# Reordering TensorE and ScalarE work around the first attention's softmax in a four-block transformer kernel

## The chip, the cores and the metric

One core of a Trainium2 chip. The time is the device time of one execution, in microseconds (us), taken as the median over executions.

## What is computed

The input is cut into 16 by 16 patches (25 per image, 32 images, so 800 tokens of 192 channels). Four residual blocks follow, each closed by a layer normalization: the linear attention of block 0, a mixture of eight experts, a differential attention, and an attention with adapters. The change lies in block 0 only. Cut to what matters, in the reference's own names:

```
q = (x @ Wq)   -> 2 heads of 24 columns, all 8 output heads share them in two sets
kv = (x @ Wkv) -> 8 heads of keys k (scaled by 24 ** -0.5) and of values v
attn = softmax(einsum('bghnd,bghne->bghde', k, v), axis=-1)     # 24 x 24 per image and head
out  = einsum('bghde,bgne->bghnd', attn, q)
h    = layernorm(x + out @ Wproj + bproj)
```

The softmax is not over tokens: it is over the last axis of a 24 by 24 product of keys and values per image and head, and the queries are then multiplied by it.

## The kernel before, in words

Each engine (TensorE `pe`, ScalarE `act`, VectorE `dve`, GpSimd `pool`, SyncE `sp`) has an instruction list written out by hand, and runs it strictly in that order. Semaphores order the engines against each other, and `wait_ge(s, n)` holds an engine, with all that stands behind it in its list, until the semaphore has reached n. There is no planner: what is late on one engine is decided by the position in its list and by its waits.

Block 0's attention is staged like this.

- `queries(n)` (L694) makes the queries of one half of the tokens, n = 0, 1, into PSUM banks 6 and 7. They are copied to `q0` in two shares: ScalarE's `q0_out(n)` (L1190, semaphore `q0_act`) and VectorE's `q0_out(n)` (L1471, semaphore `q0_dve`).
- `keys_values(g)` and `keys_by_values(g)` (L701, L721) make keys, values and their products for eight groups of four images, g = 0 to 7. ScalarE and VectorE copy keys and values out (`kv_out`). The products of two groups make one round r, in PSUM bank r, r = 0 to 3.
- VectorE's `shift0(r)` (L1478) takes off the row's maximum and writes `s0` (semaphore `s0_shifted`). ScalarE's `exp0(r)` (L1197) makes `e0` of it (`s0_exp`). `s0` and `e0` have two buffers, r % 2, and they lie in the memory of `h_tok` and `x_tok`, by which names the profile shows them. VectorE's `norm0(r)` (L1486) sums and takes the reciprocal. The weighting of `e0` into `a0` is GpSimd's for rounds 0 to 2 (L512 to L519, `a0_ready`) and VectorE's for round 3 (L1495 to L1498, `a0_last`).
- `turn_a0(r)` (L732) transposes `a0` in four matmuls into bank 4 or 5. ScalarE's `a0T_out(r)` (L1203) copies the result to `a0T` (`a0T_done`). `by_queries(r)` (L746) multiplies it with the queries into bank 6 or 7 for r = 0, 1 and bank 0 or 1 for r = 2, 3. Its first call also waits for both shares of both `q0_out`.
- `o0_out(half)` of ScalarE (L1207) and the loop at L1534 of VectorE copy the result of rounds 0 and 1 (half 0) and of rounds 2 and 3 (half 1) to `o0`.
- `residual(t)` (L760) puts the block's own input into the accumulating banks 2 to 5 for the seven token tiles t, and `project0(t)` (L767) adds the output projection to it. The tiles 0 to 3 lie in banks 2 and 3, which rounds 2 and 3 of the softmax have used before.

The layer normalization, the routing of the experts and all else follow from `project0`.

The lists around the change, before it. TensorE, after the last group (L787 to L800): `turn_a0(0)`, `turn_a0(1)`, `by_queries(0)`, `by_queries(1)`, `turn_a0(2)`, `residual(0..3)`, `turn_a0(3)`, `by_queries(2)`, `by_queries(3)`, `residual(4..6)`, and then `project0(0..6)`. ScalarE (L1229 to L1239): `kv_out(6)`, `kv_out(7)`, `exp0(2)`, `q0_out(1)`, `a0T_out(0)`, `a0T_out(1)`, `exp0(3)`, `a0T_out(2)`, `o0_out(0)`, `a0T_out(3)`, `o0_out(1)`. VectorE (L1520 to L1524), which the change does not touch: `kv_out(7)`, `norm0(2)`, `q0_out(1)`, `shift0(3)`, `norm0(3)`, and then its copies to `o0`. ScalarE's copies all go through one helper, so that the profile shows them as L1142.

A small piece that a sentence can't say is the wait that stands in front of the first multiplication by the queries:

```
pe.wait_ge(a0T_done, r + 1)
if r == 0:
    pe.wait_ge(q0_act, 2)
    pe.wait_ge(q0_dve, 2)
```

Of the kernel before, what the change touches and what calls it, by code (L numbers as in the profile page):

```python
# [73 lines left out]
def rows(t):  # L74
    return min(128, T - 128 * t)
# [7 lines left out]
def build(nc, io):  # L83
    with ExitStack() as ctx:
# [3 lines left out]
        def sem(name):  # L88
            return ctx.enter_context(nc.semaphore(name))

        ps = ctx.enter_context(nc.psum_tensor("ps", [128, 8, 512], F32))


        consts = sb("consts", [128, sum(w for _, w in CONSTS)])
        w0a, w0b = (sb(n, [r, sum(w for _, w in cols)]) for n, r, cols in (("w0a", 128, W0A), ("w0b", CB + 1, W0B)))
        w1a, w1b = (sb(n, [r, sum(w for _, w in cols)]) for n, r, cols in (("w1a", 128, W1A), ("w1b", 104, W1B)))

        def col(pack, cols, name, r0=0, r1=None):
# [166 lines left out]
        inv_ready, a0_ready, a0_last = sem("inv_ready"), sem("a0_ready"), sem("a0_last")  # L265
# [31 lines left out]
        def wait(eng, s, value):  # L297

            if not isinstance(value, int) or value > 0:
                eng.wait_ge(s, value)  # L300
# [4 lines left out]
        def tok_bank(first, t):  # L305

            return ps[0:rows(t), first + t // 2, (t % 2) * C:(t % 2) * C + C]
# [331 lines left out]
        def _(pe):  # L639
# [92 lines left out]
            def turn_a0(r):  # L732

                if r < 3:
                    pe.wait_ge(a0_ready, r + 1)
                else:
                    pe.wait_ge(a0_last, 1)
                pe.wait_ge(kv_act, G)
                pe.wait_ge(kv_dve, G)
                wait(pe, a0T_done, r - 1)  # L740
                for j in range(4):
                    mm = pe.transpose(ps[:, 4 + r % 2, 128 * j:128 * j + 128],
                                      a0[:, r % 2, j // 2, 2 * (j % 2):2 * (j % 2) + 2, :, :], ident)
                mm.then_inc(a0T_ready, 1)

            def by_queries(r):  # L746
# [5 lines that stand above are left out]
                if r == 2:  # L752
                    pe.wait_ge(s0_shifted, 4)
                for j in range(4):
                    mm = pe.matmul(ps[:, O0_BANK[r // 2] + r % 2, 4 * N * j:4 * N * j + 4 * N], a0T[:, 4 * r + j, :],
                                   q0[:, :, :, 4 * r + j, :].rearrange("p a b t -> p (a b) t"), start=True, stop=True)
                if r % 2:
                    mm.then_inc(o0_ready, 1)

            def residual(t):  # L760

                n, cols = rows(t), slice(128 * t, 128 * t + rows(t))
                out = tok_bank(2, t)
                pe.matmul(out[:, 0:CA], xpa[:, cols], ident, start=(t % 2 == 0), stop=False, skip_group_check=True)
                pe.matmul(out[:, CA:C], xpb[0:CB + 1, cols], ident[0:CB + 1, 0:CB], start=False, stop=False, skip_group_check=True)
# [19 lines left out]
            keys_by_values(G - 1)  # L785
            pe.wait_ge(const_in, 16)
            turn_a0(0)  # L787
            turn_a0(1)
            by_queries(0)
            by_queries(1)  # L790
            turn_a0(2)
            pe.wait_ge(s0_shifted, 4)
            for t in range(4):
                residual(t)
            turn_a0(3)
            by_queries(2)
            by_queries(3)
            pe.wait_ge(a0T_done, 4)
            for t in range(4, TT):
# [340 lines left out]
        def _(act):  # L1140
            def copy(out, in_):
                return act.activation(out, in_, ACT.Copy)  # L1142
# [38 lines left out]
            def kv_out(g):  # L1181

                act.wait_ge(kv_ready, g + 1)
                if g >= 4:
                    act.wait_ge(s0_ready, g - 3)
                for i in range(3):
                    copy(*values0(g, i))
                copy(*keys0(g, 0, 96)).then_inc(kv_act, 1)

            def q0_out(n):  # L1190

                act.wait_ge(q0_ready, n + 1)
                for quad in (0, 2):
                    ins = copy(*queries_out(quad, n))
                ins.then_inc(q0_act, 1)

            def exp0(r):  # L1197

                act.wait_ge(s0_shifted, r + 1)
                wait(act, a0_ready, r - 1)  # L1200
                act.activation(e0[:, r % 2], s0[:, r % 2], ACT.Exp, scale=D0 ** -0.5).then_inc(s0_exp, 1)

            def a0T_out(r):  # L1203
                act.wait_ge(a0T_ready, r + 1)
                copy(a0T[:, 4 * r:4 * r + 4, :], ps[:, 4 + r % 2, :]).then_inc(a0T_done, 1)
# [17 lines left out]
            for g in range(4):  # L1223
                kv_out(g)
            exp0(0)
            kv_out(4)
            kv_out(5)
            exp0(1)
            kv_out(6)  # L1229
            kv_out(7)  # L1230
            exp0(2)
            q0_out(1)
            a0T_out(0)
            a0T_out(1)
            exp0(3)
            a0T_out(2)
# [652 lines left out]
```

## Time and profile before

| | |
|---|---|
| time, three runs | 321.22, 322.69 and 319.92 us, median 321.22 |
| the profiled execution | 321.22 us, of which the profile's span is 319.4 us |
| TensorE busy (matmul) | 288.5 us, 90% of the span |
| VectorE, ScalarE, GpSimd busy | 159.8, 105.7, 119.5 us |
| mean granted TensorE clock | 0.973 of full |

The span runs from the first to the last instruction. The 1.82 us between span and time lie outside the instructions. A busy TensorE is not a TensorE at its peak, since some of its matmuls are fillers that keep the clock up (the helper `keep_busy`, L644) and since the end of each matmul is modelled.

### The profile page before, as it was taken

What the parts mean: (1) busy time and instruction counts of PE and PEld (TensorE: products, weight loads), DVE (VectorE), ACT (ScalarE), POOL (GpSimd) and SP (SyncE); (2) the same over time, 40 slices, a digit from 0 to 9 for tenths busy, and PEclk for the clock granted to TensorE, in tenths of its full rate; (3) what the DMA queues carried; (4) which work ended last, traced back from release to release, by engine and by line L of the source; (5) the groups of instructions that cost most, each with busy time, mean ns of one, the idle gap of its engine ahead of it and who ended that gap; (6) DMA issues with size and microseconds to landing.
All of it is one profiled execution on the core that took longest, in us unless ns stands there. A gap on an engine that the chain in (4) does not pass through costs nothing.

```text
span 319.4 us, 6656 instructions
## 1 busy us (share of the span) xinstructions
PE 288.5 (90%) x2638; PEld 241.1 (75%) x2638; DVE 159.8 (50%) x471; ACT 105.7 (33%) x252; POOL 119.5 (37%) x182
## 2 busy tenths in 40 slices
PE   8969989796999999999999888877989899999991
PEld 8936788556999899999999448855757765767780
DVE  3887877681131201111110294677767747284765
ACT  5778683301211121221211006574313100772330
POOL 8771205914245544343322226515523200154211
PEclk9999999989999999999999999999589999999997
DMA  7999402002577789998960500000000000000002
GB/s 255 382 317 326 129 0 79 0 2 63 164 239 281 219 286 276 316 292 277 321 199 12 154 25 2 0 3 2 2 2 2 0 2 0 2 2 2 2 2 77
DMA packets 12033, 37.68 MB, mean 118 GB/s; under 512 B 1914, under 2 KB 5882, under 8 KB 11771
## 3 DMA queue, kind: packets, MB, share of 16 engines
q1 hardware_dynamic: 10083, 33.32, 31.9%
q0 software_dynamic: 1920, 3.93, 4.1%
q8 instruction: 21, 0.34, 0.5%
q14 instruction: 9, 0.07, 0.1%
HBM read 34.06 MB, written 3.19 MB: 117 GB/s over the span
## 4 chain that ended last, share of the span: by engine, by line
PE 69%; DVE 12%; issue 7%; DMA 4%; ACT 3%; POOL 3%; SPq 0%; POOLq 0%; DVEq 0%
PE ps L893 11%; PE ps L880 8%; PE ps L881 8%; PE ps L644 5%; PE ps L958 4%; PE ps L923 4%; PE ps L1072 3%; DMA xs<-x_rows,from_row 3%; PE ps L934 2%; PE ps L944 2%; PE ps L771 2%; PE ps L969 1%; PE ps L671 1%; DVE st L1732 1%; DVE s L1733 1%
## 5 line engine op out<-in xcount | busy, mean ns | idle before, releaser
L1681 DVE COPY ys<-ps 128x192 f32<-128x192 f32 x20 | 7.2, 358 | 79.7 <-PE ps L893 79.7
L1264 ACT ACTIVATE hid<-ps 128x768 f32<-128x768 f32 x20 | 16.2, 811 | 92.4 <-PE ps L881 92.4
L880 PE MATMUL ps<-xga,w1t 128*128 128x128 f32 x240 | 46.4, 274 | 0.0
L881 PE MATMUL ps<-xgb,w1u 65*128 65x128 f32 x240 | 46.4, 274 | 0.0
L893 PE MATMUL ps<-w1t,hid 128*128 128x192 f32 x240 | 42.2, 326 | 0.0
L558 POOL DMA_INDIRECT y_rows<-ys,to_row x20 | 19.8, 991 | 57.8 <-DVE ys L1681 57.5
L893 PEld LDWEIGHTS ps<-w1t,hid 128*128 128x128 f32 x240 | 38.6, 190 | 0.0
L644 PE MATMUL ps<-w1a,consts 128*128 128x384 f32 x92 | 36.8, 533 | 1.3 <-DVE h_tok L1553 1.3
L880 PEld LDWEIGHTS ps<-xga,w1t 128*128 128x128 f32 x240 | 36.3, 191 | 0.0
L881 PEld LDWEIGHTS ps<-xgb,w1u 65*128 65x128 f32 x240 | 36.3, 191 | 0.0
L597 POOL COPY v_bd<-v_f 32x192 f32<-32x192 f32 x64 | 22.1, 345 | 35.6 <-ACT v_f L1142 31.8
L525 POOL TENSOR_TENSOR rstd<-veps,neg_half 128x2 f32<-128x2 f32 (+1 forms) x16 | 10.6, 662 | 47.8 <-DVE veps L1569 47.8
L644 PEld LDWEIGHTS ps<-w1a,consts 128*128 128x128 f32 x92 | 17.8, 205 | 10.5 <-DVE h_tok L1553 1.9
L552 POOL DMA_INDIRECT xs<-x_rows,from_row x20 | 19.6, 981 | 12.6 <-DVE from_row L1655 6.8
L1732 DVE TENSOR_REDUCE st<-ps 128x24 f32<-128x600 f32 (+2 forms) x24 | 11.2, 467 | 23.9 <-PE ps L934 23.9
L958 PEld LDWEIGHTS ps<-p1T,v_bd 128*64 128x64 f32 x384 | 18.3, 147 | 3.1 <-issue 3.1
L958 PE MATMUL ps<-p1T,v_bd 128*64 128x25 f32 x384 | 20.0, 227 | 0.1
L1313 ACT ACTIVATE e<-s 128x600 f32<-128x600 f32 (+1 forms) x16 | 9.3, 580 | 31.3 <-DVE s L1733 31.3
L934 PEld LDWEIGHTS ps<-k_bd,qT 64*32 64x32 f32 x576 | 8.1, 111 | 10.7 <-issue 8.8
L606 POOL TENSOR_TENSOR p<-e 128x200 f32<-128x200 f32 x8 | 4.9, 609 | 25.9 <-DVE e L1747 20.1
L1305 ACT ACTIVATE k_bd<-ps,consts 128x400 f32<-128x400 f32 (+1 forms) x28 | 14.3, 595 | 0.5 <-PE ps L1016 0.4
L934 PE MATMUL ps<-k_bd,qT 64*32 64x100 f32 x576 | 11.8, 266 | 2.1 <-DVE k_bd L1694 1.1
(257 smaller groups left out, 570.1 us busy)
## 6 DMA issues: line engine op xcount, KB each, us to landing
w1t<-in_wt SPq DMA_DIRECT2D x20, 960.0 KB, 5.3
w1u<-in_wu SPq DMA_DIRECT2D x20, 240.0 KB, 6.5
pat<-in_pat SPq DMA_DIRECT2D x6, 496.0 KB, 5.9
w1a<-in_w1a SPq DMA_DIRECT2D x1, 1322.0 KB
y<-y_rows SPq DMA_DIRECT2D x6, 192.0 KB, 3.3
w1b<-in_w1b SPq DMA_DIRECT2D x1, 835.2 KB
x_rows<-x_tok SPq DMA_DIRECT2D x3, 192.0 KB, 2.0
out<-x_tok SPq DMA_DIRECT2D x6, 96.0 KB, 1.7
```

The costliest lines, as they stand in the source:

```text
L552: pool.indirect_dma_start(xs[:, b, :], None, io["x_rows"], bass.IndirectOffsetOnAxis(from_row[:, j:j + 1], 0)).then_inc(gathered[b], 16)
L558: pool.indirect_dma_start(io["y_rows"], bass.IndirectOffsetOnAxis(to_row[:, j:j + 1], 0), ys[:, b, :], None).then_inc(scattered[b], 16)
L597: pool.tensor_copy(dst, src).then_inc(v_placed, 1)
L644: pe.matmul(ps[:, bank, 0:width], ident, w1a[:, 0:width] if width > 128 else ident, start=True, stop=True)
L880: pe.matmul(out, w1t[:, b, 128 * k:128 * k + 128], xga[:, j % 2, :], start=True, stop=False)
L881: mm = pe.matmul(out, w1u[0:CB + 1, b, 128 * k:128 * k + 128], xgb[:, j % 2, :], start=False, stop=True)
L893: mm = pe.matmul(ps[:, Y_BANK[use % 2], 0:C], hid[:, j % 2, 128 * k:128 * k + 128], w1t[:, b, HID + C * k:HID + C * k + C], start=(k == 0) ...
L934: mm = pe.matmul(ps[32 * i:32 * i + 32, 2 * (g % 2) + bank, 4 * N * slot:4 * N * slot + 4 * N], qT[row:row + 64, stack, g // 4, at:at + 32 ...
L958: mm = pe.matmul(ps[rr:rr + 64, 5, at:at + N], v_bd[:, IG * g + i, b, :], p1T[:, g % 2, b, 32 * i:32 * i + N], start=True, stop=True)
L1264: act.activation(hid[:, j % 2, :], z, ACT.Relu).then_inc(hid_done, 1)
L1305: ins = act.activation(k_bd[0:m, stack, h, n * HALF:n * HALF + HALF], src, ACT.Copy, scale=head_mask1[0:m, h:h + 1])
L1732: link(dve.tensor_reduce(top2, src, AX.X, ALU.max))
```

## The change

Three edits, all in block 0.

1. TensorE's list. `by_queries(0)` now comes ahead of `turn_a0(1)`. The four residual tiles come ahead of `turn_a0(2)`, and `by_queries(2)` ahead of `turn_a0(3)`.
2. ScalarE's list. `exp0(2)` is moved behind `q0_out(1)` and `a0T_out(0)`.
3. `exp0(r)` no longer waits for `a0_ready` to reach r - 1, which had kept it off a buffer of `e0` that GpSimd was still reading. The copies of the transposed rounds that now stand ahead of it imply the same.

```
             keys_by_values(G - 1)
             pe.wait_ge(const_in, 16)
             turn_a0(0)
+            by_queries(0)
             turn_a0(1)
-            by_queries(0)
             by_queries(1)
-            turn_a0(2)
             pe.wait_ge(s0_shifted, 4)
             for t in range(4):
                 residual(t)
+            turn_a0(2)
+            by_queries(2)
             turn_a0(3)
-            by_queries(2)
             by_queries(3)
...
             def exp0(r):
 
                 act.wait_ge(s0_shifted, r + 1)
-                wait(act, a0_ready, r - 1)
                 act.activation(e0[:, r % 2], s0[:, r % 2], ACT.Exp, scale=D0 ** -0.5).then_inc(s0_exp, 1)
...
             exp0(1)
             kv_out(6)
             kv_out(7)
-            exp0(2)
             q0_out(1)
             a0T_out(0)
+            exp0(2)
             a0T_out(1)
             exp0(3)
             a0T_out(2)
```

## Rows read from the trace of the kernel before

**Rows 1.** The page, part 1: busy time, share and instructions of each engine.

```profile
PE 288.5 (90%) x2638; PEld 241.1 (75%) x2638; DVE 159.8 (50%) x471; ACT 105.7 (33%) x252; POOL 119.5 (37%) x182
```

**Rows 2.** The chain of waits that ended last, 36 to 51 us: start, length, what.

```profile
36.91 2.03 PE ps L755 x16
...
39.41 0.60 ACT a0T L1142
...
42.86 0.61 ACT a0T L1142
...
43.51 1.13 PE ps L755 x8
...
45.95 4.88 PE ps L771 x28
```

**Rows 3.** The timeline of ScalarE, 34 to 43 us: start, length, instruction, idle before.

```profile
34.42 0.51 ACT L1201 ACTIVATE x_tok<-h_tok 128x384 f32<-128x384 f32 x1
35.21 0.67 ACT L1142 ACTIVATE q<-ps 32x200 f32<-32x200 f32 x2 [0.27 <-PE ps L699]
36.26 1.09 ACT L1142 ACTIVATE a0T<-ps 128x512 f32<-128x512 f32 x2 [0.39 <-PE ps L742]
...
40.03 2.80 ACT L1142 ACTIVATE o<-ps 24x208 f32<-24x208 f32 x8
```

**Rows 4.** The timeline of VectorE, 34 to 40 us.

```profile
34.97 0.55 DVE L1488 TENSOR_REDUCE st<-x_tok 128x16 f32<-128x384 f32 x1 [0.28 <-ACT x_tok L1201]
...
35.84 0.75 DVE L1475 COPY q<-ps 32x200 f32<-32x200 f32 x2
...
37.21 0.56 DVE L1484 TENSOR_TENSOR h_tok<-ps,st 128x384 f32<-128x384 f32 x1
38.36 0.55 DVE L1488 TENSOR_REDUCE st<-x_tok 128x16 f32<-128x384 f32 x1 [0.59 <-ACT x_tok L1201]
...
39.23 0.63 DVE L1497 TENSOR_TENSOR a<-x_tok,st 128x192 f32<-128x192 f32 x2
```

**Rows 5.** The timeline of TensorE, 35 to 42 us.

```profile
36.91 2.03 PE L755 MATMUL ps<-q,a0T 128*128 128x100 f32 x16 [0.25 <-ACT a0T L1142]
38.78 0.60 PE L742 MATMUL ps<-consts,a 128*128 128x128 f32 x4
39.21 0.39 PE L764 MATMUL ps<-consts,xpa 128*128 128x128 f32 x2
...
40.95 0.60 PE L742 MATMUL ps<-consts,a 128*128 128x128 f32 x4
41.39 1.03 PE L755 MATMUL ps<-q,a0T 128*128 128x100 f32 x8
```

**Rows 6.** The timeline of GpSimd, 36 to 38 us.

```profile
36.40 1.00 POOL L517 TENSOR_TENSOR a<-x_tok,st 128x192 f32<-128x192 f32 x2 [2.42 <-PE ps L742]
```

**Rows 7.** Windows: length, busy of each engine, then clock, DMA share, GB/s.

```profile
38.00:40.00 2.00, 2.00 (x21) 2.00 (x20) 1.57 (x5) 0.91 (x2) 0.00 (x0) 1.00 0.00 0
...
60.00:61.00 1.00, 0.00 (x0) 0.00 (x0) 0.89 (x5) 0.10 (x1) 0.94 (x2) 1.00 0.00 0
...
63.00:63.50 0.50, 0.50 (x2) 0.48 (x2) 0.43 (x3) 0.40 (x1) 0.50 (x1) 0.55 0.00 0
...
66.00:66.50 0.50, 0.50 (x2) 0.20 (x2) 0.50 (x2) 0.00 (x0) 0.00 (x0) 0.54 0.00 0
...
72.00:73.00 1.00, 0.00 (x0) 0.00 (x0) 0.00 (x0) 0.00 (x0) 0.90 (x1) 1.00 0.37 95
```

**Rows 8.** The timeline of TensorE, 221 to 238 us, the score matmuls of block 2.

```profile
221.35 0.85 PE L934 MATMUL ps<-k_bd,qT 64*32 64x100 f32 x48 [1.05 <-ACT qT L1142]
...
226.48 1.25 PE L934 MATMUL ps<-k_bd,qT 64*32 64x100 f32 x48
...
233.24 1.03 PE L934 MATMUL ps<-k_bd,qT 64*32 64x100 f32 x48
...
237.27 0.85 PE L934 MATMUL ps<-k_bd,qT 64*32 64x100 f32 x48
```

More of the change, by code:

```diff
@@ L787, in _ @@
             turn_a0(0)
+            by_queries(0)
             turn_a0(1)
-            by_queries(0)
             by_queries(1)
-            turn_a0(2)
             pe.wait_ge(s0_shifted, 4)
@@ L794, in _ @@
                 residual(t)
+            turn_a0(2)
+            by_queries(2)
             turn_a0(3)
-            by_queries(2)
             by_queries(3)
@@ L1199, in exp0 @@
                 act.wait_ge(s0_shifted, r + 1)
-                wait(act, a0_ready, r - 1)
                 act.activation(e0[:, r % 2], s0[:, r % 2], ACT.Exp, scale=D0 ** -0.5).then_inc(s0_exp, 1)
@@ L1230, in _ @@
             kv_out(7)
-            exp0(2)
             q0_out(1)
             a0T_out(0)
+            exp0(2)
             a0T_out(1)
```

## The prediction

> **What bounds the kernel now.** I read the page first. TensorE has matmuls in flight for 90% of the span and no other engine for more than 50% [rows 1]. That says who is probably late, but not in this stage, so the chain of waits between 36 and 51 us came next. The reader is to see there that the chain changes hands between two engines: TensorE multiplies by the queries, ScalarE copies a transposed round, copies the result of half 0, copies the next transposed round (42.86 us), and only then TensorE can multiply the last round by the queries, `by_queries(3)` at 43.51. From there TensorE runs on into the 28 matmuls of the projection at 45.95 [rows 2]. So the stage is bound by a handover between TensorE and ScalarE, and the start of `by_queries(3)` is the one number that sets when block 0 ends. Behind it come 0.94 us of its own matmuls, the last residual tiles and the projection, in the same order in both kernels. I therefore work out that one start, by going through the timelines of the engines [rows 3 to 6] and then through the new lists.
>
> The link that the diff doesn't show lies on VectorE. Its list is `norm0(2)`, `q0_out(1)`, `shift0(3)`, `norm0(3)`. `norm0(2)` waits for `exp0(2)`, and `by_queries(0)` waits for VectorE's `q0_out(1)`, which stands behind `norm0(2)`. Before the change this costs nothing: `exp0(2)` runs at 34.42 us, in a hole of ScalarE ahead of its `q0_out(1)` at 35.21 [rows 3]. `norm0(2)` starts at 34.97 and the copy of the queries ends at 36.59 [rows 4], ahead of `by_queries(0)` at 36.91 [rows 5].
>
> **The change part by part.** All times below are those of the profiled execution.
>
> *`exp0(2)` behind `a0T_out(0)`.* `a0T_out(0)` can't be earlier than before: TensorE's work up to `turn_a0(0)` is unchanged, so it starts at 36.26. The pair of such copies took 1.09 us and one alone 0.60, so the next instruction starts 0.49 us later, at 36.75 [rows 2, 3]. `exp0(2)` takes 0.51 to 0.52 us and ends at 37.27. VectorE's `norm0(2)` starts 0.04 us behind it, as it did (34.93 to 34.97), so at 37.31. From the start of `norm0(2)` to the start of the query copy it was 35.84 - 34.97 = 0.87 us, and that copy takes 0.75 us [rows 4]. It ends at 38.93. So `by_queries(0)` starts at 38.97 where it was 36.91: a new wait of 2.06 us on `q0_dve`. Behind it on TensorE's list stands everything else of the stage.
>
> *`by_queries(0)` ahead of `turn_a0(1)`.* Before, the two transposes ran back to back, and the copy of round 1 by ScalarE was hidden under `by_queries(0)`. Two `by_queries` take 38.78 - 36.91 = 1.87 us, one 0.935; a transpose of a round holds TensorE for 39.21 - 38.78 = 0.43 us [rows 5], and its copy starts 39.41 - 38.78 = 0.63 us behind the transposes' start and takes 0.60 us [rows 2, 5]. So `turn_a0(1)` starts at 39.90, `a0T_out(1)` runs from 40.53 to 41.13, and `by_queries(1)` starts at 41.17. The copy of round 1 is now bare: (0.63 - 0.43) + 0.60 + 0.04 = 0.84 us in which TensorE waits.
>
> *The residuals ahead of `turn_a0(2)`.* `by_queries(1)` ends at 42.10. `s0_shifted` has reached 4 by then: `shift0(3)` ended 37.77 - 34.97 = 2.80 us behind the start of `norm0(2)` [rows 4], which is now 40.11. The four residual tiles take 40.95 - 39.21 = 1.74 us [rows 5], to 43.84. `turn_a0(2)` starts there, against 38.78 before, and ScalarE's `a0T_out(2)` at 43.84 + 0.63 = 44.47 against 39.41. These 1.74 us cost in full: before, they ran while ScalarE was busy with its copies, now the copy that the chain needs stands behind them.
>
> *From `a0T_out(2)` on.* ScalarE's list is unchanged here: `a0T_out(2)`, then the eight copies of `o0_out(0)` (2.80 us [rows 3]), then `a0T_out(3)`. `by_queries(3)` started 43.51 - 39.41 = 4.10 us behind the start of `a0T_out(2)` [rows 2]. What else could be late is not: `by_queries(2)` and `turn_a0(3)` need 0.64 + 0.94 + 0.43 + 0.20 us of these 4.10 and fit under `o0_out(0)`. So `by_queries(3)` starts at 44.47 + 4.10 = 48.57, against 43.51: 5.06 us later.
>
> *What is hidden.* GpSimd's weighting of round 2 takes 1.00 us [rows 6] and begins when `norm0(2)` has its reciprocal, 38.18; it ends at about 39.3, while `turn_a0(2)` comes at 43.84. If that cover were gone it would be its 1.00 us. `exp0(3)` moves behind `a0T_out(1)`, 41.04 to 41.56, `norm0(3)` follows at 41.60, and its last multiplication ends (39.86 - 38.36) = 1.50 us later [rows 4], at 43.10. `turn_a0(3)` wants it at 44.47 + 0.64 + 0.94 = 46.05, so 2.9 us of cover are left. VectorE's copies of half 0 then start at 43.0 and not at 39.8; they take under 3.0 us and are over by 46, ahead of ScalarE's share (45.0 to 47.8), so ScalarE's is the later one in both kernels.
>
> *The removed wait in `exp0`.* The semaphore had been passed long before the instruction came up. The trace shows no price of a wait that is met. The nearest rows bound it: between the exponential at 34.42 (0.51 us) and the next instruction there is nothing that the wait could have added, and a wait that was not met was left 0.04 us behind its releaser (34.93 to 34.97 [rows 3, 4]). I take 0, bounds -0.1 and 0.1 us for both calls together.
>
> *Downstream.* Everything behind is on that chain, and there is nothing that arrives at a fixed moment and could swallow the delay: the DMA share in 38 to 40 us is already 0.00 [rows 7], so the first four experts' weights and all others are in before the stage ends. The next transfers are issued by what block 0 produces. I carry the 5.06 us over in full. The sum by parts: 2.06 (wait for the queries) + 0.43 (`turn_a0(1)`, which used to be done while ScalarE copied round 0, and now stands behind `by_queries(0)`) + 0.84 (bare copy of round 1) + 1.74 (residuals in front) = 5.07, and by the start times above 5.06. The profiled execution took 321.22 us, which is also the median of the runs, so 321.22 + 5.06 = 326.3 us. The uncertainty of the steps themselves is small, some 0.3 us each way (eight handovers of 0.04 us, and how close ScalarE packs its instructions).
>
> **The clock, weighed against the trace.** After the change TensorE is empty from about 36.2 to 38.97, then again for 0.8, 0.7 and 1.9 us. In the trace the granted clock fell once after such a stretch (nothing in flight in 60 to 61 us, 0.55 in 63.0 to 63.5, back in 66.0 to 66.5, so half clock, 1.2 GHz, for some 3.4 us) and once it didn't (nothing in flight in 72 to 73, clock 1.00) [rows 7]. If it falls here, 3.4 us of matmuls at half rate cost 1.7 us more. The Trainium skill, "TensorE: Matmul & The Clock Gate", section "HAM oscillation — how this bites in real kernels", says that gaps in which TensorE idles bring the slow clock back and that what follows a gap then starts slow; by that rule the change would pay twice for each of its waits. This is the third rival below, whose price is worked out from the rows and not from the page.
>
> **The rivals.**
> Rival A, the query wait isn't in the way (`q0_dve` is reached in time after all, because I have misread what VectorE waits for). Then `by_queries(0)` starts at 36.91, `turn_a0(1)` at 37.85, its copy runs 38.48 to 39.08, `by_queries(1)` 39.12 to 40.05, the residuals wait for `s0_shifted` until 40.15 and end at 41.89, `a0T_out(2)` starts at 42.52, `by_queries(3)` at 46.62: 3.11 us, so 324.3 us. For it: ScalarE's `q0_act` alone is met at 35.9. Against it: rows 4 have the query copy behind `norm0(2)`, which was held by the exponential for 0.28 us even before.
> Rival B, on the other side: not slower beyond what can be told. In block 2 the granted clock fell to half in this execution. The steps between groups of score matmuls took 233.24 - 226.48 = 6.76 us and 226.48 - 221.35 = 5.13 us, and 237.27 - 233.24 = 4.03 us once the clock was back [rows 8]. The fall costs 2.73 + 1.10 = 3.8 us. A stage that starts 5 us later may meet the clock in another state, and then gives them back: 326.3 - 3.8 = 322.5 us. It decides if the fall is gone in most executions of the changed kernel and present in most of before. For it: the three times of before lie 2.8 us apart. Against it: the same idle places in block 2 are still there, and nothing in the change touches them.
> Rival C, the clock falls in the stage itself: 326.3 + 1.7 = 328.0 us. For it the gap of 2.8 us; against it the empty microsecond at 72 us that left the clock alone [rows 7], and that the work ahead of the gap, up to 36 us, is dense.
> Rival D, the delay is swallowed downstream, or the change doesn't do what it says (the compiler or a wait keeps the old order): 321.2 us. Nothing in the profile speaks for it.
>
> **How the numbers follow.** Forecast 0.66, A 0.07, B 0.10, C 0.14, D 0.03. The likeliest gives 326.3 us. The range runs from 323.8, below A and with half of the 1.4 us by which the runs of before lie around their median, to 328.8, above C with 0.8 us to spare; it leaves out B, D and tails of some 0.05. About 1% (3.2 us) is what a measurement of this kernel can tell from no change. Slower by more than that means above 324.4 us: the forecast, C and half of A, with tails off, 0.85. Within 1%: B, most of D and the other half of A, 0.13. Faster: 0.02.
>
> **What would show it.** In the changed profile `by_queries` (the first L755 or its new line) starts at about 39.0 us and its idle time before is ended by VectorE's query copy, not by ScalarE. ScalarE's exponential of round 2 starts at 36.75 and VectorE's reduction at 37.31. The transpose of round 1 is behind the first eight query matmuls, and TensorE waits some 0.8 us for the copy. `a0T_out(2)` starts at 44.5, `by_queries(3)` at 48.6, the projection at 51.0. All that follows in the chain comes 5 us later. If the first query matmuls come at 37 us, Rival A holds; if the granted clock is under 1.00 between 38 and 48 us, C; if block 2 has steps of 4 us throughout, B. The forecast is wrong altogether if the projection starts less than 3 us later than it did.

## The result, and the profile of the changed kernel

The changed kernel took 334.29 us (median of 4 runs: 330.98, 333.32, 335.26 and one of 427.85), the kernel before on the same chip 320.57 us. Medians are over all runs of a kernel, and ratios leave out the runs in which the chip was in a slower state. The ratio is 1.0386, with a 95% interval of 1.030 to 1.048: about 12.4 us slower. I had forecast 5.1 us slower, and a range that ended at 328.8 us. The sign was right, and the size was less than half of what was measured.

The profiled execution took 333.53 us, with a span of 331.7 us against 319.4. The mean granted clock is 0.943 against 0.973. The page shows at once where to look: the line of the granted clock in tenths of full speed, in 40 slices of 8.3 us each (the kernel before first, 8.0 us each, then the changed one).

```profile
PEclk9999999989999999999999999999589999999997
PEclk9999855787899999999999999999999999999997
```

The fifth to eleventh slices of the changed kernel (33 to 91 us) stand at 8, 5, 5, 7, 8, 7 and 8, where full is 9. The stage that was changed lies in the fifth to eighth.

The timeline of TensorE in that stage, with the residual tiles (L764, L765) left out:

```profile
35.67 0.65 PE L742 MATMUL ps<-consts,a 128*128 128x128 f32 x4
39.17 2.00 PE L755 MATMUL ps<-q,a0T 128*128 128x100 f32 x8 [2.84 <-DVE q L1474]
40.96 1.06 PE L742 MATMUL ps<-consts,a 128*128 128x128 f32 x4
42.70 2.03 PE L755 MATMUL ps<-q,a0T 128*128 128x100 f32 x8 [0.69 <-ACT a0T L1142]
...
47.88 1.06 PE L742 MATMUL ps<-consts,a 128*128 128x128 f32 x4
49.62 2.03 PE L755 MATMUL ps<-q,a0T 128*128 128x100 f32 x8 [0.69 <-ACT a0T L1142]
51.45 1.06 PE L742 MATMUL ps<-consts,a 128*128 128x128 f32 x4
53.19 2.03 PE L755 MATMUL ps<-q,a0T 128*128 128x100 f32 x8 [0.69 <-ACT a0T L1142]
...
57.57 7.13 PE L771 MATMUL ps<-w0a,o 128*128 128x192 f32 x28
```

Two things are to be seen. The first is the wait of 2.84 us in front of the first multiplication by the queries, ended by VectorE's query copy (`DVE q L1474`) and not by ScalarE. The second is that every group takes longer: eight matmuls by the queries 2.0 us where they took 1.03, four transposes 1.06 where they took 0.60 [rows 5], and the 28 of the projection 7.13 where the same view had 4.95 before (4.88 in the chain of [rows 2]). These are the same instructions on the same shapes. Windows over the stretch give the reason (columns as in [rows 7]):

```profile
37.50:38.00 0.50, 0.00 (x0) 0.00 (x0) 0.47 (x2) 0.00 (x0) 0.00 (x0) 1.00 0.04 16
38.00:38.50 0.50, 0.00 (x0) 0.00 (x0) 0.47 (x2) 0.00 (x0) 0.12 (x1) 0.66 0.00 0
46.00:47.00 1.00, 1.00 (x7) 1.00 (x6) 0.96 (x4) 0.00 (x0) 0.00 (x0) 0.50 0.00 0
60.00:61.00 1.00, 1.00 (x5) 1.00 (x4) 0.46 (x2) 0.00 (x0) 0.00 (x0) 0.50 0.00 0
62.00:62.50 0.50, 0.50 (x5) 0.50 (x4) 0.00 (x0) 0.00 (x0) 0.49 (x1) 0.94 0.00 0
```

The clock falls between 38.0 and 38.5 us, inside the gap, to half (1.2 GHz), and is back at full only just behind 62 us: it was down for 24 us in all. Busy columns of 1.00 beside a clock of 0.50 show how a full TensorE can be a slow one.

VectorE and ScalarE in the gap, each from its own timeline:

```profile
37.40 0.55 DVE L1487 TENSOR_REDUCE st<-x_tok 128x16 f32<-128x384 f32 x1 [2.62 <-ACT x_tok L1200]
...
38.27 0.74 DVE L1474 COPY q<-ps 32x200 f32<-32x200 f32 x2
39.05 0.56 DVE L1480 TENSOR_REDUCE st<-ps 128x16 f32<-128x384 f32 x1
39.64 0.56 DVE L1483 TENSOR_TENSOR h_tok<-ps,st 128x384 f32<-128x384 f32 x1
43.09 0.55 DVE L1487 TENSOR_REDUCE st<-x_tok 128x16 f32<-128x384 f32 x1 [2.90 <-ACT x_tok L1200]
```

```profile
36.36 0.60 ACT L1142 ACTIVATE a0T<-ps 128x512 f32<-128x512 f32 x1 [0.39 <-PE ps L742]
36.86 0.51 ACT L1200 ACTIVATE x_tok<-h_tok 128x384 f32<-128x384 f32 x1
```

They answer to [rows 3, 4]: the exponential follows the copy of the transposed round by 0.50 us, and VectorE stands for 2.62 us until it is there, where it had stood for 0.28.

How late each mark of the two profiled executions is (changed minus before):

| mark | before | changed | later by |
|---|---|---|---|
| first transpose, `turn_a0(0)` | 35.57 | 35.67 | 0.10 |
| `by_queries(0)` | 36.91 | 39.17 | 2.26 |
| `by_queries(3)` | 43.51 | 53.19 | 9.68 |
| projection starts | 45.88 | 57.57 | 11.69 |
| first filler after the projection | 50.76 | 64.63 | 13.87 |
| first gathered rows transposed | 73.47 | 87.38 | 13.91 |
| first score matmuls of block 2 | 202.93 | 218.42 | 15.49 |
| end of the span | 319.4 | 331.7 | 12.3 |

Between the gather and block 2 another 1.6 us were lost: the clock was down once more as the experts' matmuls began. In block 2, 3.2 us came back. The windows of the changed kernel:

```profile
72.00:73.00 1.00, 1.00 (x3) 0.53 (x2) 0.89 (x5) 0.74 (x2) 1.00 (x1) 0.65 0.00 0
...
89.50:92.50 3.00, 3.00 (x16) 3.00 (x16) 0.11 (x1) 0.00 (x0) 0.95 (x1) 0.50 0.25 68
...
238.00:249.00 11.00, 9.65 (x190) 7.51 (x191) 9.24 (x16) 3.66 (x10) 6.66 (x17) 1.00 0.01 3
```

The first of them shows a fall of another kind. The clock went down at 72.3 us and stayed down for 6.8 us, though TensorE's timeline has no idle time from 57.6 us on. So an idle gap is not the only thing that a fall can follow. It cost nothing on the marks (13.87 and 13.91 us). The third window lies where the clock had been down before, 15.5 us later: here it is at 1.00, which is what Rival B foretold. The score matmuls of that stretch, from TensorE's timeline, with the same idle place of 1.05 us ahead of the first:

```profile
236.85 0.85 PE L934 MATMUL ps<-k_bd,qT 64*32 64x100 f32 x48 [1.05 <-ACT qT L1142]
...
240.65 0.85 PE L934 MATMUL ps<-k_bd,qT 64*32 64x100 f32 x48
...
245.64 0.85 PE L934 MATMUL ps<-k_bd,qT 64*32 64x100 f32 x48
...
249.60 0.84 PE L934 MATMUL ps<-k_bd,qT 64*32 64x100 f32 x48
```

The same four starts were 5.13, 6.76 and 4.03 us apart before [rows 8]; here it is 3.80, 4.99 and 3.96. So 3.2 us came back and not the 3.8 of Rival B, which had taken 4.03 us for every step at the full clock, where the second takes 4.99.

### The profile page after: what moved, and what is told of

Same layout as the page of the kernel before. It is cut to its first block, busy times and chain, and to the rows that moved or that the text cites. A ratio compares the mean times of both kernels' runs of the same rounds, so it can differ in the third digit from the quotient of the medians.

```text
span 331.7 us, 6654 instructions
## 1 busy us (share of the span) xinstructions
PE 297.0 (90%) x2638; PEld 248.5 (75%) x2638; DVE 159.9 (48%) x471; ACT 105.5 (32%) x252; POOL 119.7 (36%) x182
## 4 chain that ended last, share of the span: by engine, by line
PE 69%; DVE 15%; issue 5%; DMA 4%; POOL 3%; ACT 3%; SPq 0%; POOLq 0%; DVEq 0%
PE ps L893 11%; PE ps L880 8%; PE ps L881 8%; PE ps L923 4%; PE ps L958 4%; PE ps L644 3%; PE ps L1072 3%; DMA xs<-x_rows,from_row 2%; PE ps L755 2%; PE ps L771 2%; PE ps L934 2%; PE ps L944 2%; PE ps L969 1%; PE ps L671 1%; DVE st L1731 1%
## 5 line engine op out<-in xcount | busy, mean ns | idle before, releaser
L880 PE MATMUL ps<-xga,w1t 128*128 128x128 f32 x240 | 47.4, 279 | 0.0
L881 PE MATMUL ps<-xgb,w1u 65*128 65x128 f32 x240 | 47.4, 279 | 0.0
L880 PEld LDWEIGHTS ps<-xga,w1t 128*128 128x128 f32 x240 | 37.3, 195 | 0.0
L881 PEld LDWEIGHTS ps<-xgb,w1u 65*128 65x128 f32 x240 | 37.3, 195 | 0.0
L644 PE MATMUL ps<-w1a,consts 128*128 128x384 f32 x92 | 35.5, 518 | 1.3 <-DVE h_tok L1552 1.3
L644 PEld LDWEIGHTS ps<-w1a,consts 128*128 128x128 f32 x92 | 17.2, 198 | 10.2 <-DVE h_tok L1552 1.9
L958 PEld LDWEIGHTS ps<-p1T,v_bd 128*64 128x64 f32 x384 | 17.0, 137 | 3.0 <-issue 3.0
L958 PE MATMUL ps<-p1T,v_bd 128*64 128x25 f32 x384 | 18.6, 220 | 0.1
L944 PE MATMUL ps<-consts,p 128*128 128x128 f32 x48 | 8.5, 287 | 5.1 <-POOL p L607 4.8
```

The costliest lines, as they stand in the source:

```text
L644: pe.matmul(ps[:, bank, 0:width], ident, w1a[:, 0:width] if width > 128 else ident, start=True, stop=True)
L880: pe.matmul(out, w1t[:, b, 128 * k:128 * k + 128], xga[:, j % 2, :], start=True, stop=False)
L881: mm = pe.matmul(out, w1u[0:CB + 1, b, 128 * k:128 * k + 128], xgb[:, j % 2, :], start=False, stop=True)
L944: mm = pe.transpose(ps[:, 4, 128 * b:128 * b + 128], p1[:, g % 2, b, :, :], ident[:, :])
L958: mm = pe.matmul(ps[rr:rr + 64, 5, at:at + N], v_bd[:, IG * g + i, b, :], p1T[:, g % 2, b, 32 * i:32 * i + N], start=True, stop=True)
```

## The experiments

My theory after the result: the order of the instructions costs the 5.1 us that I had worked out, and the rest is the clock, which falls because of the gap ahead of `by_queries(0)`. The rival: the orders cost more than worked out, or the clock falls for another reason than this gap. All ratios are against the kernel before, measured together with it on the same chip. "Relative start" below is the start of `by_queries(3)` counted from `turn_a0(0)`: 43.51 - 35.57 = 7.94 us before, 13.00 by my prediction, and 53.19 - 35.67 = 17.52 in the changed kernel.

**Filling the first gap** (e1). In the changed kernel:

```
             turn_a0(0)
+            keep_busy(5, 12)
             by_queries(0)
```

> The changed kernel with twelve filler matmuls (128 columns, into the idle bank 5) between turn_a0(0) and by_queries(0), where TensorE stood empty for 2.84 us. Nothing else moves. Theory: the granted clock fell only because of this gap (0.66 in 38.0 to 38.5 us). Then it stays at 1.00 to 60 us, by_queries(0) still starts at 39.2, by_queries(3) at about 48.7, the projection at 51.1, and the time is 326 to 327 us. Rival 1: the three shorter gaps behind it (0.7 us each) and the light work between them are enough: the clock falls some us later, and the time stays at 330 us or more. Rival 2: the time was never lost to the clock but to the waits: by_queries(3) at 53 us as in the changed kernel.

Measured: 330.69 us, ratio 1.025 (1.010 to 1.040). TensorE's timeline:

```profile
35.42 0.66 PE L742 MATMUL ps<-consts,a 128*128 128x128 f32 x4
35.91 2.84 PE L644 MATMUL ps<-consts 128*128 128x128 f32 x24
38.91 1.11 PE L755 MATMUL ps<-q,a0T 128*128 128x100 f32 x8 [0.16 <-DVE q L1475]
39.86 0.60 PE L742 MATMUL ps<-consts,a 128*128 128x128 f32 x4
41.14 1.14 PE L755 MATMUL ps<-q,a0T 128*128 128x100 f32 x8 [0.69 <-ACT a0T L1143]
...
43.87 0.61 PE L742 MATMUL ps<-consts,a 128*128 128x128 f32 x4
45.16 1.14 PE L755 MATMUL ps<-q,a0T 128*128 128x100 f32 x8 [0.69 <-ACT a0T L1143]
46.14 0.60 PE L742 MATMUL ps<-consts,a 128*128 128x128 f32 x4
48.61 2.03 PE L755 MATMUL ps<-q,a0T 128*128 128x100 f32 x8 [1.87 <-ACT a0T L1143]
```

The relative start is 48.61 - 35.42 = 13.19 us, at a clock of 1.00 up to 48 us. So Rival 2 is out, and the working of the order holds within 0.2 us. But the time stayed 3 us and more too high: the clock fell at the end of the last gap of 1.87 us (0.55 in 48.5 to 49.0 us) and was back at 55.4. My theory missed the time, and Rival 1 had it (330 us or more), though the gaps of 0.7 us that it named left the clock at 1.00. In this profile, filling the first gap moved the fall to the next long one.

**Breaking the link on VectorE** (e2). In the changed kernel, on VectorE's list:

```
+            q0_out(1)
             norm0(2)
-            q0_out(1)
             shift0(3)
```

> The changed kernel with VectorE's q0_out(1) ahead of its norm0(2), so that the copy of the queries no longer waits for the exponential that was moved back. Theory: the start of by_queries(0) goes back from 39.2 to about 37.0 us, the gap is gone and with it the fall of the clock; what is left are the bare copy of round 1, the transposition and the residuals in front: by_queries(3) at about 46.7 us against 43.5 before, time 323.5 to 325 us. Rival 1: the clock falls all the same (by the gaps of 0.7 us): 328 us or more. Rival 2: the order on VectorE costs as much later (shift0(3) and norm0(3) late): a0T_out(2) later than 43 us at a clock of 1.00.

Measured: 331.24 us, ratio 1.028 (1.014 to 1.042); the profiled execution, the fastest of the five, took 326.35. `by_queries(0)` starts at 37.25, 1.34 us behind `turn_a0(0)` as before, and `by_queries(3)` at 46.97, which is 11.06 us behind `turn_a0(0)`: 3.12 us later than in the kernel before. The link on VectorE is shown. The time lay above the 323.5 to 325 us that I expected: the clock was 1.00 to 49.0 us and then down for 3.4 us, beginning 2 us behind the end of the 1.87 us gap. So Rival 1 (328 us or more) had the better of the time, though not for the gaps it named.

**ScalarE's part alone** (e3), in the kernel before:

```
                 act.wait_ge(s0_shifted, r + 1)
-                wait(act, a0_ready, r - 1)
...
-            exp0(2)
             q0_out(1)
             a0T_out(0)
+            exp0(2)
             a0T_out(1)
```

> The kernel before with only ScalarE's edits (exp0(2) behind a0T_out(0), no wait in exp0); TensorE's order is that of before. Theory: by_queries(0) is held until 39.2 us, TensorE stands empty for about 2.3 us, by_queries(3) comes 2.2 us late at full clock (45.8 us), and the time is 322.8 us if the clock stays up, and some 6 us more if it falls as it did in the changed kernel. By the theory that the gap makes it fall I expect the fall: 326 to 330 us. Rival: the whole loss comes from TensorE's order, and this kernel is within 1 us of before.

Measured: 325.79 us (10 runs), ratio 1.012 (1.007 to 1.017), which is 3.9 us. The gap is there, 2.40 us, and the clock falls behind it, but it is up again by 44.5:

```profile
36.39 1.09 PE L742 MATMUL ps<-consts,a 128*128 128x128 f32 x8
39.88 2.85 PE L755 MATMUL ps<-q,a0T 128*128 128x100 f32 x16 [2.40 <-DVE q L1474]
```

```profile
40.00:40.50 0.50, 0.50 (x6) 0.50 (x6) 0.47 (x2) 0.00 (x0) 0.09 (x1) 1.00 0.00 0
41.00:44.00 3.00, 3.00 (x17) 3.00 (x15) 2.40 (x7) 0.85 (x2) 0.00 (x0) 0.50 0.00 0
45.00:46.00 1.00, 1.00 (x12) 1.00 (x11) 0.85 (x3) 0.96 (x4) 0.00 (x0) 1.00 0.00 0
```

By the marks, `by_queries(3)` starts 11.32 us behind `turn_a0(0)` (47.71 - 36.39), 3.4 us more than before. Of these 2.15 are the wait. Half of 3.4 us of low clock is 1.7, and 0.4 of it is taken up by TensorE's last wait (0.70 us where it was 1.09). Here the clock cost about what I had given Rival C, and not the 6 us that I expected in this run, whose time lies just under my 326 to 330 us. The rival of this experiment, that the whole loss is TensorE's order, is out.

**TensorE's part alone** (e4). The kernel before with the first hunk of the change and nothing else:

```
             turn_a0(0)
+            by_queries(0)
             turn_a0(1)
-            by_queries(0)
...
-            turn_a0(2)
...
+            turn_a0(2)
+            by_queries(2)
             turn_a0(3)
-            by_queries(2)
```

> The kernel before with only TensorE's new order; ScalarE's list and the wait in exp0 are those of before, so exp0(2) is done at 34.9 us and the queries are copied by 36.6. Theory: by_queries(0) at 36.9, no gap over 0.8 us, clock 1.00 to 60 us, by_queries(3) at 46.6 us (3.0 us late), time 323.5 to 324.5 us. Rival: TensorE's order is what thins its work out and makes the clock fall: the time is within 2 us of the changed kernel's 333.

Measured: 327.56 us, ratio 1.019 (1.005 to 1.034). `by_queries(3)` starts at 46.95, 11.06 us behind `turn_a0(0)` (35.89). Until then all is as the theory has it. The time lies above the 323.5 to 324.5 us that I expected, since the gap of 1.87 us ahead of it brought the clock down, and here for 10 us:

```profile
45.00:46.00 1.00, 0.09 (x1) 0.00 (x0) 0.00 (x0) 0.96 (x4) 0.00 (x0) 1.00 0.00 0
46.50:56.00 9.50, 9.05 (x35) 8.69 (x36) 3.91 (x13) 3.67 (x10) 0.43 (x1) 0.50 0.01 2
57.00:58.00 1.00, 1.00 (x7) 0.78 (x6) 0.93 (x6) 0.00 (x0) 0.07 (x1) 1.00 0.00 0
```

So both parts of the change make a gap of their own that can bring the clock down, one ahead of `by_queries(0)` and one ahead of `by_queries(3)`. I had worked out the second one (1.9 us) and not priced it. The 10 us are longer than in e1 (6.8) and e2 (3.4), though the same matmuls follow the same gap without another gap.

**Filling all four gaps** (e5) of the changed kernel:

```
             turn_a0(0)
+            keep_busy(5, 12)
             by_queries(0)
             turn_a0(1)
+            keep_busy(4, 3)
             by_queries(1)
...
             turn_a0(2)
+            keep_busy(5, 3)
             by_queries(2)
             turn_a0(3)
+            keep_busy(4, 8)
             by_queries(3)
```

> The changed kernel with fillers in all four places where TensorE stands empty in this stage: 12 ahead of by_queries(0), 3 ahead of by_queries(1), 3 ahead of by_queries(2), 8 ahead of by_queries(3) (2.8, 0.7, 0.7 and 1.9 us). Theory, as mended by the first four runs (order of instructions 5.1 us, the rest is the clock, which falls behind any of the gaps of about 2 us and costs by how long it stays down): granted clock 1.00 from 36 to 60 us, by_queries(3) at 48.6 to 48.9 us, the 28 matmuls of the projection in 4.9 us instead of 7.1 from 51.1 us on, time 325.5 to 327.5 us. Rival: the clock falls even with TensorE full, because the matmuls of this stage are light (fillers cannot help): 329 us or more.

Measured: 328.25 us (6 runs, 325.04 to 334.15), ratio 1.018 (1.011 to 1.025), 5.7 us above before. The window over the whole stage and the two starts that count:

```profile
36.00:60.00 24.00, 23.72 (x189) 22.02 (x188) 16.07 (x51) 10.81 (x28) 4.23 (x8) 1.00 0.08 23
```

```profile
48.98 1.14 PE L755 MATMUL ps<-q,a0T 128*128 128x100 f32 x8
...
51.36 4.94 PE L771 MATMUL ps<-w0a,o 128*128 128x192 f32 x28
```

The clock is at 1.00 through the stage, the projection takes 4.94 us again, and the relative start is 48.98 - 35.79 = 13.19. The instruction order is the same as in the changed kernel, which took 334.29 (by the two ratios, 2.1% more), so TensorE's idle time as such costs some 6 us by way of the clock. The rival, that the clock falls in this stage with TensorE full, is out. The median lies 0.8 us above my expectation; the profile shows the clock down again at 63.5 us, where TensorE had no gap, at 80.5 and, for 10 us, in block 2.

**All but the first gap filled** (e9), the same edit without its first line. Against the changed kernel:

```
             turn_a0(1)
+            keep_busy(4, 3)
...
             turn_a0(2)
+            keep_busy(5, 3)
...
             turn_a0(3)
+            keep_busy(4, 8)
```

> The changed kernel with fillers only in the three later gaps (3, 3 and 8); the first gap of 2.84 us is left open. In the changed kernel the clock fell at 38.2 us and was back only after 62 us, though TensorE had matmuls in flight for most of that time, with gaps of 0.7 us at half clock. Theory: the first gap makes it fall and the later gaps keep it down; with these filled it falls at about 38 us and is back after one stretch of 3.4 us, as in the kernel with ScalarE's part only, or after two. by_queries(3) then at 50.3 to 51.5 us, time 327.5 to 330 us. Rival: once down it stays down for the whole stage whatever lies in the gaps: 332 us or more.

Measured: 328.93 us (4 runs within 0.6), ratio 1.025 (1.020 to 1.030). The windows:

```profile
40.00:40.50 0.50, 0.50 (x5) 0.50 (x6) 0.47 (x2) 0.00 (x0) 0.11 (x1) 1.00 0.00 0
41.00:43.50 2.50, 2.50 (x14) 2.50 (x13) 0.55 (x1) 1.01 (x2) 0.00 (x0) 0.50 0.00 0
44.50:60.00 15.50, 15.40 (x119) 14.05 (x117) 10.41 (x36) 7.78 (x21) 2.08 (x3) 1.00 0.04 14
```

With the first gap open the clock falls at 40.5 to 41.0 and is back before 44.5. `by_queries(3)` starts at 50.94, 14.53 us behind `turn_a0(0)` and so 1.34 behind the filled one. This tells the two parts of the surprise apart. The first gap is enough for the fall. With the three small ones behind it (0.7 us each at half clock) the clock stayed down for 24 us, and with them filled for 3.4. That is one profile against one, but the other executions agree: the mean clock was 0.963 to 0.970 in all four here, and 0.943 to 0.953 in the undisturbed ones of the changed kernel. Small gaps aren't the only thing that decides it, as the 10 us of e4 show.

**The removed wait put back** (e7), in the changed kernel, one execution:

```
                 act.wait_ge(s0_shifted, r + 1)
+                wait(act, a0_ready, r - 1)
```

> The changed kernel with the wait on a0_ready put back into exp0. Both theories give the same: exp0(2) at 36.9 us and the start of by_queries(0) at 39.2 us, within 0.1 us of the changed kernel. If the removed wait had a price or a gain of its own, exp0(2) starts more than 0.1 us later than 0.50 us behind the start of a0T_out(0).

Measured: 334.37 us. `a0T_out(0)` starts at 38.03 and the exponential at 38.52, 0.49 behind, and `by_queries(0)` comes 3.49 us behind `turn_a0(0)` (3.50 in the changed kernel). The wait shows no price. The long fall is there again: the clock was down for 20.5 us from 41.5, beginning 0.7 us behind the end of the first gap. In e9 it began 1.0 us behind it, with the three later gaps filled, and lasted 3.4. Removing the wait alone from the kernel before wasn't tried, since there `exp0(2)` would write a buffer that GpSimd may still read.

**The same delay without idle time** (e8), in the kernel before:

```
             pe.wait_ge(const_in, 16)
+            pe.wait_ge(kv_act, G)
+            pe.wait_ge(kv_dve, G)
+            keep_busy(5, 22)
             turn_a0(0)
```

> The kernel before with 22 fillers ahead of turn_a0(0), so that TensorE is full for about 4.9 us longer and all behind it comes that much later, with no gap added. It is the delay of the changed kernel without its idle time. Theory: block 0 ends 4.6 to 5 us late, the clock stays at 1.00 there, and block 2 starts 5 us late. If the fall of the clock in block 2 (half clock from 223.5 to 233.5 us in the profiled run of before) hangs on where block 2 lies in time, as my Rival B had it, it is gone here: 321.5 to 322.5 us. If it hangs only on the gaps, which are the same, it stays: 325 to 327 us.

Measured: 326.1 us (325.29 to 327.79), ratio 1.0135 (1.008 to 1.019), 4.3 us; the fillers hold `turn_a0(0)` for 5.0 us (37.38 to 42.40). Windows:

```profile
37.00:60.00 23.00, 21.68 (x184) 20.16 (x185) 14.77 (x49) 10.33 (x27) 3.08 (x5) 1.00 0.07 22
230.50:239.50 9.00, 9.00 (x97) 6.33 (x95) 5.47 (x10) 2.77 (x8) 4.99 (x13) 0.50 0.01 2
```

A delay of 5 us, made of dense work, costs 4.3 us (2.6 to 6.0 by the interval), about its own length. In block 2 the clock fell in the profiled execution (327.79 us), and the others had a mean clock of 0.979 to 0.985 against its 0.974, with times down to 325.3. So with the same idle places the fall comes in some executions and seems shorter or absent in others. A start some 6 us later (first score matmuls at 209.54 us, 202.93 before) didn't rule it out. Whether a later start can is not tested apart, but the profiles lean that way: the clock stood at 1.00 throughout block 2 in the six of them with these idle places unfilled and its first score matmuls at 211.25 us or later (the changed kernel, e1, e2, e4, e7, e9), and fell in the four at 210.26 us or earlier (before, e3, e5, e8).

**The kernel before, filled** (e6), in search of a version that beats both:

```
             by_queries(2)
+            keep_busy(4, 4)
             by_queries(3)
...
-            keep_busy(3, 4, 384)
+            keep_busy(3, 5, 384)
...
-                        keep_busy(2 * (step % 2), 1, 384)
+                        keep_busy(2 * (step % 2), 2 if step == 4 and call == 0 else 1, 384)
```

> The kernel before, not the changed one, with fillers in three of its own idle places: 4 of 128 columns ahead of by_queries(3) (1.1 us empty), one more of 384 ahead of the first group taken for the gather of the experts' rows (1.7 us), and one more of 384 in step 4 of block 2 (1.05 us empty at 220.3 us), ahead of the place where the clock of the kernel before fell and cost about 3.8 us by my prediction. Theory: the fall in block 2 goes away or becomes rarer, 318 to 321 us. Rival: the fall there is decided by where the stage lies in time and not by this one gap: same as before, or up to 1 us slower by the fillers.

Measured: 319.63 us (12 runs, 317.83 to 321.52), ratio 0.9941 (0.9908 to 0.9974). It is the fastest version, 1.9 us faster than before, and the interval keeps clear of 1. In eight of twelve executions the mean clock was 0.983 or above. The fall in block 2 is rarer or shorter, not gone (the profiled execution, one of the slower at 321.26 us, has 3.4 us of it from 217.75 on).

**The changed kernel with all of these fillers** (e10): the four lines of the run with all gaps filled, and from the last diff the two later ones:

```
-            keep_busy(3, 4, 384)
+            keep_busy(3, 5, 384)
...
-                        keep_busy(2 * (step % 2), 1, 384)
+                        keep_busy(2 * (step % 2), 2 if step == 4 and call == 0 else 1, 384)
```

> The changed kernel with the fillers of e5 in this stage and the two later fillers of e6 (ahead of the first gathered rows, and step 4 of block 2). Theory: this is the new order at a clock that is up in nearly all places, so against the kernel before with the same fillers (319.6 us) it shows the price of the order alone, 5.1 us: 324.5 to 325.5 us. Rival: the new order costs more than its own stage shows: 327 us or more.

Measured: 325.46 us (323.98 to 326.38), ratio 1.0135 (1.009 to 1.019). Against the filled kernel before, the ratios differ by 1.9%, 6.2 us; by the two medians it is 5.8. The relative start is again 49.82 - 36.63 = 13.19, 5.25 us more than before. The order alone thus costs 5.2 us in its stage and 5 to 6 in the time, and the difference is within what these intervals allow.

**Two more fillers in the kernel before** (e11), on top of the three:

```
-            keep_busy(3, 3, 384)
+            keep_busy(3, 5, 384)
             pe.wait_ge(moec_cast, 1)
```

> The kernel before with the three fillers of e6 and two more of 384 columns ahead of the counting of the experts' picks, where TensorE stood empty for 1.5 us at 59.6 us and the clock fell behind it. The chain there runs over VectorE. Theory: these fillers fit into the gap and change little (the fall there lay beside VectorE's work): 319 to 320 us, as e6. Rival: they run over the end of the gap and delay the counting: 320.5 us or more.

Measured: 321.35 us (12 runs), ratio 1.001 (0.997 to 1.005). The gain of the three fillers is gone, as the rival had it (320.5 us or more). The profiled execution, the slowest of the twelve (325.29 us), shows one way: the clock was at half from 57.6 to 64.4 us, the fillers ran from 58.62 to 64.96, and the counting, whose input VectorE began to write at 61.92, started at 64.80. In the kernel before it started 0.36 us behind that write (60.75 and 61.11). In that execution the fillers were longer than the gap. Whether they were in the faster executions, these runs don't tell.

## Why the prediction was wrong

Step by step, as the prediction put them:

- *The link on VectorE* was right, and is shown by the releaser of the 2.84 us wait and by e2, in which it is broken. `exp0(2)` came 0.50 us behind the start of `a0T_out(0)` (0.49 forecast), and `by_queries(0)` 3.50 us behind `turn_a0(0)` (3.40).
- *The order of the instructions* was right in size: 5.25 us at a clock of 1.00 where I had 5.06. The steps between, forecast and then measured with the first gap filled: `turn_a0(1)` to `by_queries(1)` 1.27 and 1.28, from there to `turn_a0(2)` 2.67 and 2.73, from there to `by_queries(3)` 4.73 and 4.74. Rival A's 3.11 was measured as 3.12 where its condition holds.
- *The removed wait* at nothing was right, by the one execution of e7.
- *Nothing downstream swallows the delay* was right to 203 us: no mark came nearer again.
- *The step that failed is the weighing of the clock.* I gave the fall a chance of 0.14 and one length, 3.4 us, from the one fall that the rows showed around 63 us. It came, and in the changed kernel it lasted 24 us. Counted from `turn_a0(0)`, 17.52 - 13.19 = 4.3 us were lost to it by `by_queries(3)`; by the marks 2.0 more by the start of the projection, and 2.2 in the projection: 8.5 us instead of 1.7. A longer fall stood in the same rows: [rows 8] show one that slowed two steps, between 221 and 233 us. I used it for Rival B and forgot it for C. I had also listed the gaps of 0.8, 0.7 and 1.9 us behind the first and given them no part in the price.
- *The chance of C* was too small. Gaps of 1.87 to 2.84 us brought the clock down in this stage in the profiles of all seven kernels that had one open (the changed one, e1, e2, e3, e4, e7 and e9). The kernel before and the five others (e5, e6, e8, e10, e11) have none above 1.1 us there, and their clock stood at 1.00 through the stage.
- *Rival B* was half right: block 2 kept its clock in the changed kernel's profile, and 3.2 us came back (3.8 forecast). Its reason, that the stage lies elsewhere in time, stays open: the dense delay kept the fall in its profile, while all the profiles in which block 2 started later still were without it.

The account of the 12.3 us between the two profiled executions: 0.1 before the stage, 5.25 for the order, 8.5 for the long fall, 1.6 for the fall at 89.5 us, and 3.2 given back in block 2.

The rule that I weighed is that of the Trainium skill's "TensorE: Matmul & The Clock Gate", section "HAM oscillation — how this bites in real kernels": idle gaps bring the slow clock back, and what follows starts slow. The trace agrees for gaps of 1.87 to 2.84 us in this stage, which are shorter than the waits of 3 to 5 us in that section's example. It doesn't bear out what I made of the rule, that each wait is paid twice: the gaps of 0.7 us left a full clock at 1.00 (e1, e2, e4). In the section's example every wait throws the kernel back. Here the clock, once down, stayed down over three more waits.

## What to carry to other kernels

A wait added ahead of TensorE has two prices: its own length, and what the clock takes afterwards. Work out the gap from the lists first, then look whether the matmuls behind it have small gaps of their own, for with these a fallen clock can stay down much longer (3.4 us with them filled, 20 to 24 with them open). Filled gaps are no promise of a short fall: e4 had 10 us with no gap behind. Where an edit moves an instruction on one engine, follow all that stands behind its result on the others' lists: here the exponential held the copy of the queries, which nothing in the diff names. And fillers that are shorter than their gap cost nothing in this stage (the relative start was 13.19 us with one gap filled and with all four): they brought the changed kernel from 334 to 328 us, and three of them the kernel before from 321.8 to 319.6. Too many can run over the end of a gap, above all at half clock, as in the profile of e11.

## What the runs showed of the hardware that I had not expected

- The clock can fall inside a gap of under 3 us and stay at half for 20 to 24 us while TensorE has matmuls in flight nearly all the time (24 us in the changed kernel, 20.5 us with the wait put back).
- In block 0's attention a gap of 1.87 us was enough when TensorE's clock was full (e1, e2, e4), and one of 1.1 us was not (before, e8). The length of one gap doesn't decide it everywhere: in block 2 of the kernel before, the long fall came 2 us behind a gap of 1.05 us [rows 8], with one of 0.54 us between, and the gap of 1.7 us ahead of the first gathered rows left the clock at 1.00 in three profiles (before, e3, e8).
- The clock can fall without idle time ahead: at 72.3 us in the changed kernel, for 6.8 us, and ahead of the counting of the experts' picks in all the experiments but e8 and e10. TensorE has no idle time above 0.2 us in the 6 us before any of these falls.
- Behind the same gap of 1.87 us, with the same matmuls after it, the clock was down for 3.4 us (e2), 6.8 us (e1) and 10.2 us (e4). The reason stays open.
- The same idle places in block 2 brought the clock down for 10 us in some profiles (before, e5, e8) and not at all in others. What decides it stays open.
